# Second layer's feed-forward moved into the attention block, first layer's waits split, high parts of the weight chunks rounded by ScalarE

### What does this kernel compute?

```python
x = x + L0_ffn(einsum('bsi,boi->bso', x, weight[ids]), gate_w, base_w, base_b, lora_A, lora_B)
# attention: rmsnorm and rope on q and k, k_all = [cached, own], v_all = [cached, own]
scores = where(valid, einsum('bqhd,bkhd->bhqk', q, k_all) * SCALE, -1e30)
o = einsum('bhqk,bkhd->bqhd', softmax(scores), v_all).reshape(b, s, 4096)
y = einsum('bse,de->bsd', o, Wo)
# feed-forward of layer 1
top_vals, top_idx = top_k(einsum('bsr,er->bse', y @ Wq_w.T, keys), 16)
gate = sum(one_hot(top_idx, 64) * softmax(top_vals), axis=-2)
out = ((y @ A_w.T).reshape(..., 64, 8) * gate[..., None]).reshape(..., 512) @ B_w.T * 2
x = x + out
```

### What was edited?

The first layer's constants, base weights and low-rank weights get semaphores of their own; the wait for the constants moves to where they are first read, and the base weights are split in two halves. The fourth adapter's load is issued before the page tables'. In the first attention unit, the steps left over from layer 0 stand later in each engine's list. In every unit the high part of the weight chunk is copied by ScalarE and no longer by GpSimd. The layer 1 feed-forward uses the attention's buffers and banks, and its parts for batches 0 and 1 stand between the steps of the last unit; its own block and the GpSimd copies of its input are gone. Cut to its core:

```diff
-        sp.dma_start(iota8[:, :], rows(t["expert"], E0)).then_inc(s_const, 16)
+        sp.dma_start(iota8[:, :], rows(t["expert"], E0)).then_inc(s_iota, 16)
         sp.dma_start(base_raw[:, :, :], t["baseT"].rearrange("(k p) n -> p k n", p=128)).then_inc(s_base, 16)
-        sp.dma_start(lb_raw, t["loraBT"]).then_inc(s_base, 16)
+        sp.dma_start(lb_raw, t["loraBT"]).then_inc(s_lb, 16)
...
+        next_w(3)
...
         sp.dma_start(row_in[:, :], t["row_in"]).then_inc(s_pages, 16)
-        next_w(3)
...
+            dve.wait_ge(s_const, 4 * 16)
...
+            if n == 0:
+                dve.wait_ge(s_iota, 16)
...
-                dve.wait_ge(s_whi, 2)
-                V.tensor_tensor(base_lo, base_raw[:, :, :], base_hi.bitcast(F32), ALU.subtract).then_inc(s_wlo, 1)
-                dve.wait_ge(s_whi, 3)
+                for half in range(2):
+                    part = slice(HK2 * half, HK2 * (half + 1))
+                    dve.wait_ge(s_whi, 2 + half)
+                    V.tensor_tensor(base_lo[:, part], base_raw[:, part], base_hi[:, part].bitcast(F32), ALU.subtract).then_inc(s_wlo, 1)
+                dve.wait_ge(s_whi, 4)
                 V.tensor_tensor(lb_lo, lb_raw, lb_hi.bitcast(F32), ALU.subtract).then_inc(s_wlo, 1)
...
-        dve.wait_ge(s_const, 5 * 16)
...
-                act.wait_ge(s_base, 32)
-                A.activation(base_hi, base_raw[:, :, :], ACT.Copy).then_inc(s_whi, 1)
+                act.wait_ge(s_base, 16)
+                A.activation(base_hi[:, 0:HK2], base_raw[:, 0:HK2], ACT.Copy).then_inc(s_whi, 1)
+                A.activation(base_hi[:, HK2:KT], base_raw[:, HK2:KT], ACT.Copy).then_inc(s_whi, 1)
+                act.wait_ge(s_lb, 16)
...
             if n == 0:
-                pe.wait_ge(s_wlo, 3)
+                pe.wait_ge(s_whi, 3)
             else:
+                if n == 1:
+                    pe.wait_ge(s_wlo, 4)
                 low_out(n - 1, 1 - slot)
             product(p_r[slot][:, :], [((yT_hi[:, k, :], yT_lo[:, k, :]), (base_hi[:, k, :], base_lo[:, k, :]))
-                                      for k in range(KT)], stop=False).then_inc(s_base_mm, 1)
+                                      for k in range(KT)], stop=False, second=(s_wlo, 3) if n == 0 else None).then_inc(s_base_mm, 1)
...
-def attention(nc, t, dram, keep):
+def layer1_ffn(nc, ctx, t, dram, keep, out, junk, bank, b_kv, b_q, b_y, b_o, s_ya, s_klo, s_vs):
...
+    zg = junk[:, :, :].rearrange("p h n -> p (h n)")[:, 0:NZ]
+    zT = parts((B - 1) * CH, 128)
...
+    x1 = keep["rope"][:, :, :, :, :].rearrange("p b a c d -> p b (a c d)")
+    res = [(keep["base_raw"] if b < KT else keep["raw"])[:, b % KT] for b in range(B)]
...
+    p_y = [turned(b_y[:, :])] + [turned(bank[1][:, 0:512])] * (B - 1)
+    p_z = [[b_kv[:, :], b_q[:, :]], [bank[0][:, 0:512], bank[0][:, 512:1024]]]
+    p_qT = [p_z[slot][0][0:RD, 256:384] for slot in range(2)]
+    p_s = [p_z[slot][0][:, 384:384 + NE] for slot in range(2)]
+    p_zT = turned(bank[1][:, 512:1024])
+    p_o = b_o[:, :]
...
+        def rest():
+            for n in range(1, B):
+                if n > 1:
+                    inside(n)
+                if n < B - 1:
+                    turn_y(n + 1)
+                if n > 1:
+                    result(n - 2)
+                turn_q(n)
+                turn_z(n - 1)
+                key_scores(n)
+            result(B - 2)
+            turn_z(B - 1)
+            result(B - 1)
...
             unit(LAST - 1, 0, "body", more=False, weights=False)
+            f_loads, f_stores = last_sync(sp)
+            sp.wait_ge(s_rq, 3 * UNITS)
+            sp.wait_ge(s_rk, 3 * UNITS)
+            f_loads()
...
                 scores(u, (0, 1))
+                if n != "last":
+                    project_kv(u + 1, 1 - par)
                 if rest:
                     rest[1]()
-                if n != "last":
-                    project_kv(u + 1, 1 - par)
                 scores(u, (2, 3))
-                if rest:
-                    rest[2]()
                 if n != "last":
...
                     output(u - 1)
+                if rest:
+                    rest[2]()
                 p_turn(u, 2)
                 p_turn(u, 3)
                 pe.wait_ge(s_vs, u + 1)
+                if rest:
+                    rest[3]()
                 pv(u, par, 0)
                 p_turn(u, 4)
...
-            unit(LAST, 1, "last")
-            output(LAST)
+            turn_y, inside, turn_q, key_scores, f_rest = last_tensor(pe)
+            u = LAST
+            pe.wait_ge(s_klo, u + 1)
+            pe.wait_ge(s_qkl, 2 * u + 2)
+            scores(u, (0, 1))
+            turn_y(0)
+            scores(u, (2, 3))
+            inside(0)
+            pe.wait_ge(s_ex, 4 * u + 4)
+            p_turn(u, 0)
+            p_turn(u, 1)
+            output(u - 1)
+            turn_q(0)
+            p_turn(u, 2)
+            p_turn(u, 3)
+            pe.wait_ge(s_vs, u + 1)
+            pv(u, 1, 0)
+            p_turn(u, 4)
+            key_scores(0)
+            pv(u, 1, 1)
+            pv(u, 1, 2)
+            turn_y(1)
+            pv(u, 1, 3)
+            pv(u, 1, 4)
+            inside(1)
+            output(u)
+            f_rest()
...
+            def chunk_hi(n, par, group_par, added=None):
+                at = group_par * WCOLS + (n % B) * CH
+                wait_alone(act, s_tick_act, *([(s_ya, added)] if added is not None else []), (s_wraw[par], (n // 2) * 16 + 16))
+                A.activation(w_hi[:, bass.ds(at, CH)], w_raw[:, par], ACT.Copy).then_inc(s_wh, 1)
...
                 if more:
                     loads(u, par)
                 if n != "last":
                     own(u + 1, 1 - par)
                 for k in range(KTILES):
                     p_hi(u, k)
+                    if k == 1 and rest:
+                        rest[3]()
                     if k == 1 and n != "last":
                         cached_hi(u + 1, 1 - par)
+                        chunk_hi(u + B, par, (u // B + 1) % 2, u if n == "body" else None)
                 if n != "last":
...
-            unit(LAST, 1, "last", more=False)
-            out_hi(LAST)
+            y_hi, q_copy, qT_copy, exponential, f_rest = last_scalar(act)
+            u = LAST
+            for h in range(REP):
+                act.wait_ge(s_nb, 4 * u + h + 1)
+                A.activation(P[:, h], P[:, h], ACT.Exp, bias=nb[:, h:h + 1], scale=rstd[:, 1, h:h + 1],
+                             accum_out=den[:, h:h + 1]).then_inc(s_ex, 1)
+                if h == 0:
+                    y_hi(0)
+                if h == 1:
+                    out_hi(u - 1)
+            p_hi(u, 0)
+            q_copy(0)
+            p_hi(u, 1)
+            qT_copy(0)
+            for k in range(2, KTILES):
+                p_hi(u, k)
+            y_hi(1)
+            exponential(0)
+            out_hi(u)
+            f_rest()
         @block.vector
...
                 if rest:
...
                 biggest(0)
                 biggest(1)
                 bias(0)
                 bias(1)
-                if rest:
-                    rest[0]()
-                    rest[1]()
+                if ffn:
+                    ffn[0](0)
                 if n != "first":
                     out_norm(u - 1)
                 biggest(2)
...
                 biggest(3)
                 bias(3)
                 if rest:
-                    rest[2]()
+                    rest[1]()
                 dve.wait_ge(s_ex, 4 * u + 4)
                 V.reciprocal(rden[:, par], den[:, :]).then_inc(s_rd, 1)
                 if n != "last":
...
                     add_y(u - 1)
                 for k in range(1, KTILES):
                     p_lo(u, k)
+                    if k == 1 and rest:
+                        rest[2]()
                 if n != "last":
                     turned(u + 1, 1 - par)
...
             with dve.Fori(0, (UNITS - 2) // 2) as i:
                 unit(2 * i + 1, 1, "body")
                 unit(2 * i + 2, 0, "body")
-            unit(LAST, 1, "last")
+            y_lo, copy_scores, gated, f_rest = last_vector(dve)
+            unit(LAST, 1, "last", ffn=(y_lo,))
+            copy_scores(0)
+            y_lo(1)
+            gated(0)
             out_norm(LAST)
             add_y(LAST)
+            f_rest()
         @block.gpsimd
...
-            def chunk(n, par, group_par, added=None):
+            def chunk(n, par, group_par):
                 at = group_par * WCOLS + (n % B) * CH
-                wait_alone(pool, s_tick_pool, *([(s_ya, added)] if added is not None else []), (s_wraw[par], (n // 2) * 16 + 16))
-                G.tensor_copy(w_hi[:, bass.ds(at, CH)], w_raw[:, par]).then_inc(s_wh, 1)
```

More of the change, by code:

```diff
@@ L173, in layer0 @@
     s_const = sem("l0_const")
+    s_iota = sem("l0_iota")
+    s_lb = sem("l0_lb")
     s_ids = sem("l0_ids")
@@ L522, in scalar, with last_x1T, product @@
         x1T_hi(B - 2)
-        def last_x1():
-            store_x1(B - 1)
+        def last_x1T():
```

(230 more changed lines are left out.)

216 lines of the change are left out of this document (removed).

### What did one profiled run look like?

How to read it: one execution, slowest core, us unless ns; L and a number is a source line. 1 busy time by engine, 2 the same in 40 slices (tenths; PEclk the granted TensorE clock), 3 DMA queues, 4 the chain that set the end, 5 groups by cost and what they waited for, 6 DMA issues and landing times. The chain is left out here.

```text
span 1272.8 us, 32555 instructions
## 1 busy us (share of the span) xinstructions
PE 1235.2 (97%) x7142; PEld 1063.6 (84%) x7142; DVE 862.1 (68%) x2201; ACT 680.6 (53%) x1888; POOL 724.7 (57%) x811
## 2 busy tenths in 40 slices
PE   6996999999999999999999999999999999999797
PEld 3775888888888888888888888888888888888586
DVE  4564766777777666777676667767776677777365
ACT  3233655555566555555666555555665555556221
POOL 2344666666666666666666666666666666666100
PEclk8997999999999999999999999999999999999899
DMA  8953344333344443343433433333334433432111
GB/s 270 310 188 118 102 113 109 91 108 104 111 112 107 110 113 100 95 111 104 112 111 105 113 105 93 110 104 111 112 107 110 113 98 97 109 106 69 61 40 42
DMA packets 216634, 143.30 MB, mean 113 GB/s; under 512 B 163859, under 2 KB 177052, under 8 KB 216612
## 3 DMA queue, kind: packets, MB, share of 16 engines
q1 hardware_dynamic: 191332, 77.31, 24.4%
q10 hardware_dynamic: 20160, 48.96, 10.9%
q0 software_dynamic: 5120, 16.78, 4.7%
HBM read 134.43 MB, written 8.53 MB: 112 GB/s over the span
## 5 line engine op out<-in xcount | busy, mean ns | idle before, releaser
L930 ACT ACTIVATE P<-P,nb,rstd 128x640 f32<-128x640 f32 x256 | 235.3, 920 | 331.0 <-DVE nb L1026 324.7
L1020 DVE CUSTOM_DVE_ANT_0 P<-bank,mask 128x640 f32<-128x640 f32 x256 | 211.2, 825 | 124.4 <-PE bank L815 117.1
L910 ACT ACTIVATE pT_hi<-bank 128x512 fp32r<-128x512 f32 x320 | 179.6, 613 | 104.0 <-PE bank L834 103.9
L1002 DVE TENSOR_TENSOR pT_lo<-bank,pT_hi 128x512 fp32r<-128x512 f32 x320 | 201.8, 677 | 1.6 <-ACT pT_hi L910 1.6
L834 PEld LDWEIGHTS bank<-ident,P 128*128 128x128 f32 x1280 | 147.1, 141 | 38.8 <-ACT P L930 21.5
L834 PE MATMUL bank<-ident,P 128*128 128x128 f32 x1280 | 175.0, 276 | 3.3 <-ACT P L930 3.3
L1121 POOL TENSOR_TENSOR oT_lo<-oT,oT_hi 128x512 fp32r<-128x512 f32 x64 | 82.4, 1288 | 137.6 <-ACT oT_hi L914 137.6
L841 PE MATMUL b_o<-pT_hi,v_hi 128*128 128x512 f32 x320 | 138.8, 434 | 4.5 <-DVE pT_lo L1002 4.5
L793 PE MATMUL b_q<-wg_hi,xT 128*128 (+1 forms) x512 | 138.3, 392 | 0.0
L841 PE MATMUL b_o<-pT_lo,v_hi 128*128 128x512 f32 x320 | 126.7, 396 | 0.0
L841 PE MATMUL b_o<-pT_hi,v_lo 128*128 128x512 f32 x320 | 126.2, 394 | 0.0
(11 more groups left out here) (202 smaller groups left out, 2655.2 us busy)
## 6 DMA issues: line engine op xcount, KB each, us to landing
xT<-x1T_dram ACTq DMA_DIRECT2D x62, 512.0 KB, 4.3
wg_raw<-in_wg SPq DMA_DIRECT2D x71, 320.0 KB, 4.3
raw<-in_kT SPq DMA_DIRECT2D x1024, 16.0 KB
bc<-rden_dram SPq DMA_DIRECT2D x64, 256.0 KB, 3.1
mask<-mask_dram ACTq DMA_DIRECT2D x62, 160.0 KB, 4.4
adapter<-in_loraT SPq DMA_DIRECT2D x5, 1024.0 KB, 6.5
x1T_dram<-base_raw ACTq DMA_DIRECT2D x8, 512.0 KB, 3.1
adapter<-in_xT SPq DMA_DIRECT2D x8, 256.0 KB, 7.3
```

Of the source, the lines that this page charges most:

```text
L910: A.activation(pT_hi[:, k % NPT], bank[(k % 4) // 2][:, 512 * (k % 2):512 * (k % 2) + 512], ACT.Copy).then_inc(s_pth, 1)
L930: A.activation(P[:, h], P[:, h], ACT.Exp, bias=nb[:, h:h + 1], scale=rstd[:, par, h:h + 1], accum_out=den[:, h:h + 1]).then_inc(s_ex, 1)
L1002: V.tensor_tensor(pT_lo[:, k % NPT], bank[(k % 4) // 2][:, 512 * (k % 2):512 * (k % 2) + 512], pT_hi[:, k % NPT].bitcast(F32), ALU.subtrac ...
L1020: V.tensor_tensor_reduce(out=halves(P[:, h]), in0=bank[h % 2][:, :].rearrange("p (t n) -> p t n", t=2)[:, :, 0:NKEY // 2], in1=halves(mask ...
```

### What were the times without the change?

| | |
|---|---|
| median of 3 runs | 1274.66 us (1273.7 to 1275.09) |
| profiled execution | 1274.62 us, its span 1272.8 us, granted clock 0.988 |
| busy share of the span | TensorE 97%, VectorE 68%, GpSimd 57%, ScalarE 53% |
| DMA, mean busy share in slices 1, 2, 3 and 4 of 40 | 0.8, 0.9, 0.5, 0.3 |
| TensorE waits from 0 to 110 us | 3.7, 2.4, 2.2, 1.9, 1.7, 1.6, 1.5 us and smaller; the 1.5 us (at 106.75) is that for the low part of the last low-rank product, in the first unit |
| TensorE waits from 1170 us on | 3.3, 3.2, 2.4, 1.7, 1.1, 0.8, 0.7, 0.2 us; the 1.1 us is at the block boundary, and the first feed-forward product waits 1.5 us more |
| the two output products of the last unit, each behind one of the two longest waits | 1184.07 to 1188.49 and 1196.50 to 1201.07 us, 4.4 and 4.6 us; inside the loop the same product takes 3.0 us |

### What happened to the run time?

Change in run time: -1.2%.

The kernel with the change takes 1260.73 us (median of 4 runs, 1259.73 to 1260.82), the kernel before beside it 1274.88 us (1273.70 to 1278.83): ratio 0.9882, 95% interval 0.9860 to 0.9904. It is 14.2 us faster; 1263 us, within 1256 to 1270, had been forecast. The profiled execution took 1260.79 us, its span 1258.9 us, granted clock 0.993.

A forecast was written before the change was run, and what follows sets the result against it. TensorE, 97% busy with idle time only at the two ends, was taken to bound the kernel. 1274.7 less 4 (start), 1.5 (first unit) and 6 (end) gave 1263.2 us; predicted 1263, within 1256 to 1270.

The forecast's parts named there:

- The start: Layer 0's start: without the constants' wait and with split base weights, up to 5.9 us gained, counted as 4.
- The first unit: First attention unit: the 1.5 us wait for the last low-rank part goes, since a projection stands ahead; 1.5 us gained.
- ScalarE's copy in each unit: Every attention unit: the 0.72 us copy fits before ScalarE's next eviction, and GpSimd is off the path; worth 0.
- The end: Last unit and block boundary: filled holes and boundary 9.1 us, clock 2.6 back, less VectorE's waits; net 6 us gained.
- Its two costs: At the end, VectorE waits about 2.2 us ahead of out_norm and runs the gate chain about 3.5 us before the last.
- The clock: At the end: fewer holes keep TensorE's clock up, so two output products of 4.4 and 4.6 us give back 2.6.
- The strongest way to the other side: In 62 units ScalarE's copy delays the eviction, costing TensorE 0.3 us each: 18 us lost, 1281 us; slower 0.04.

### Why was the prediction right, and which terms were mis-sized?

The main cause of the 14.2 us is the feed-forward of layer 1, whose parts for batches 0 and 1 now stand between the steps of the last attention unit: with its own block put back and all else kept, the kernel took 1269.1 us instead of 1260.7.

- **The start, forecast at 4 us for loads that limit it.** Right in kind. Without the wait for the last constant table, VectorE's low part of batch 0, which the first gate product needs, came at 17.25 us instead of 20.99, and the turn (transposing product) of batch 1 at 25.75 instead of 30.49, 4.7 us earlier. At the first score product 3.3 us of it were left in this pair of traces, 2.9 us on the average of all traces: the next adapter product waited 0.9 us for its load, batch 3 lost another 0.9 us, and 0.6 us came back where the turns ahead of the first unit's scores ran at the full clock. The traces with the old start put that score product at 100.6 to 101.9 us and those with the new one at 96.7 to 100.6 us, so the size is rough.
- **The first unit, forecast at 1.5 us.** The wait went as forecast, from 1.53 us to nothing: the next projection now stands ahead of the last low-rank product. The stretch shrank by more, from 12.27 to 10.02 us, but 0.4 us of that is a turn left over from layer 0 that only moved behind the end of the stretch. Other traces with the new order show 9.9 to 11.0 us.
- **ScalarE's copy in each unit, forecast at 0.** Right: the copy of the weight chunk's high part takes 0.79 us inside a pause of about 1.5 us, behind which ScalarE still waits 0.83 us for TensorE. The loop takes 1061.6 us before and after, and with GpSimd copying again the kernel took 1260.9 us.
- **The end, forecast at 6 us, measured 8.3.** This is the mis-sized term. Its two costs, both for out_norm (VectorE's scaling of a unit's attention output, which the output product needs), came as forecast: the first turned probability tile stands 9.67 us behind the first score product and not 7.42, since the out_norm of the unit before waits in VectorE's list behind the low part of batch 0 (2.25 us, forecast 2.2); and the last out_norm started at 1192.99 us, 3.5 us after the last product with v had ended, behind the gate chain, the steps that pick and weigh the experts of batch 0 (forecast 3.5; before the change it started at once). The Trainium skill, PSUM — Partial Sum Buffer, section Engine vs sequencer instructions, says that ScalarE's, VectorE's and GpSimd's queues are strictly first in, first out; the trace agrees, with out_norm's inputs ready and the engine busy with the chain ahead of it. What was sized too small was the rest. Idle time from the last unit's first score product to the turn of batch 2 fell by 4.5 us net where 3.4 were forecast, since smaller waits went too that the forecast left out: 0.7 us ahead of batch 0's key scores and 0.2 us each ahead of a score product and of batch 1's product. And the 143 matmuls there were busy 28.13 us before and 24.51 after, 3.6 us for the clock where 2.6 were forecast from the two output products alone; the first feed-forward product had run at the lower clock as well.
- **The clock, forecast to give 2.6 us because fewer holes keep it up.** The speed-up of the products behind the holes appears in this pair of traces (mean clock 0.87 and 0.96 in the stretch), but keeping TensorE busy in the holes did not make the kernel faster: with useless matmuls in the two holes of the kernel before, the output product fell from 4.6 to 3.0 us and the kernel took 1275.5 us, 0.14% more than before; with the 3.5 us hole of the changed kernel filled it took 1260.6 us, the same. In both traces the lower clock turned up in the very last product instead. Among the runs of the kernel before the time follows the mean granted clock, from 1271.5 us at 0.990 to 1276.9 us at 0.984 (15 runs). What the filler did not do, the merge did: the granted clock was 0.993 to 0.994 in the four runs of the changed kernel, 0.985 to 0.991 in the six with the feed-forward's own block put back, and 0.984 to 0.989 in the ten with useless matmuls. From the last unit's first score product to the end, TensorE's idle time is 16.9 and 17.1 us in two traces without the merge and 12.2 to 12.3 us in three with it, so 4.5 to 4.8 us are holes taken up by work. Its busy time there is 80.3 and 82.8 us without and 74.8 to 77.5 us with it, for the same 460 matmuls: a part for the clock shows in every pairing, but it varied between 2.8 and 8.1 us, and that this pair showed a value near the 2.6 us of the forecast was partly luck. Why useful work in the holes keeps the clock up and useless matmuls only moved the lower clock stays open.

The Trainium skill, TensorE: Matmul & The Clock Gate, section Wait — 56ns, not 53.3ns?, gives 426.7 and 215.7 ns from start to start for 512 columns at the two clocks. The traces show the same two levels, both 9% above these figures: from start to start, four such matmuls of the output product take 1.86 us behind the 3.3 us hole of the kernel before (0.465 us each) and 0.94 us in a busy stretch of the changed kernel (0.235 each).

The strongest way to the other side, that ScalarE's copy would hold back the eviction in each unit and cost 18 us, did not come: 0.83 us of its pause are still left.

One thing the forecast had right and treated as fixed could be had back. The 3.5 us for which the gate chain stands ahead of the last out_norm are a matter of order alone: with the chain behind it the wait was gone and the kernel took 1254.8 us. A larger wait stands in both kernels and was not tried: ahead of the first product with v in the first attention unit TensorE stood idle for 4.54 us before the change and 4.64 us after it.

### What carries over to other kernels?

A stage that starts when the one before has drained has its first steps to give to the holes of the last unit before it; look for those holes in the waits of the bottleneck engine, and count the new work's helpers on the other engines, since each of them stands in an in-order list ahead of something that the old chain needs. Put what the critical chain needs first, and the new stage's chain behind it. Filling a hole with useless matmuls was no substitute here for moving work into it.

### What did the runs show of the hardware?

- The same hole of 3.4 to 3.5 us ahead of the same product was followed by a mean granted clock of 0.79 over 8 us in one execution and by 1.00 in another, of a kernel that differs in its start alone.
- With the second layer's feed-forward merged into the last unit, the 460 matmuls from that unit's first score product to the end were busy for 74.8, 76.6 and 77.5 us in three executions, without the merge for 80.3 and 82.8 us in two.
- In one execution of the changed kernel with a filler of 14 matmuls, the stretch at the lower clock (1.2 GHz) was not gone but elsewhere: the output product took 2.9 instead of 4.0 us, but in the last product the second and third parts took 1.90 and 1.88 us instead of 1.07 each.
- With fillers in both holes of the kernel before, the last output product ended 3.1 us earlier within the stretch, and the wait at the block boundary grew from 1.1 to 2.5 us; what the boundary waits for was not found.
- The load of the gate weights is issued at 5.6 us in the kernels before and after; its copy by ScalarE, which waits for the load, started at 9.94 us in one trace and at 12.27 us in the other.
